# Cross attention, 16 heads, 512 queries on 1601 keys: the keys' maxima in four pieces of 402 in place of three of 512 and a rest, in another order of work

### What is the reference?

```python
q_ = (q @ Wq + bq).reshape(b, lq, 16, 16)
k_ = (ctx @ Wk + bk).reshape(b, lv, 16, 16)
v_ = (ctx @ Wv + bv).reshape(b, lv, 16, 16)
scores = jnp.einsum('bqhd,bkhd->bhqk', q_, k_) / 4
attn = softmax(scores)                      # over the 1601 keys
out = jnp.einsum('bhqk,bkhd->bqhd', attn, v_).reshape(b, lq, 256) @ Wo + bo
x = q + out
return (x - mean(x)) / sqrt(var(x) + 1e-5) * ln_g + ln_b
```

### What does the change do?

A unit's maxima become 64 items, each of 128 queries by 402 keys (398 computed and 395 read in the last), in place of 48 of 512 and four of rests; the `R` items go. The items are dealt out as two (even tile: 2, 1; odd tile: 2, 2, 1, 2) with a limit `due` that keeps them level with the tiles. The projection and output pieces of two tiles are issued in one place, behind the first score of the even tile, and ScalarE takes them there. The order of scores, items and products with the values changes too.

```diff
 def period(u):
 
 
-    items = []
-    for p in range(PAIRS):
-        items += [("Y", u, p, t, c, i) for t in range(QTILES) for c in range(WIDE) for i in range(2)]
-        items += [("R", u, p, 0), ("R", u, p, 1)]
-    return items
+    return [("Y", u, p, t, c, i)
+            for p in range(PAIRS) for t in range(QTILES) for c in range(QUARTERS) for i in range(2)]
 
 
 def is_last_maxima(it):
-    return it[0] == "R" and it[2:] == (PAIRS - 1, 1)
+    return it[0] == "Y" and it[2:] == (PAIRS - 1, QTILES - 1, QUARTERS - 1, 1)
 
 
 LAST_TURN = ("m", UNITS - 1)
...
 FIRST_VALUES, FIRST_MAXIMA = 3, 6
 
 
-GAPS = [(1, "extra", 2), (2, 1, 1, "extra", 1)]
+
+GAPS = [("extra", 2, 1), (2, 2, 1, 2)]
 
 
 PROJECT = ([(1 + m, ("pq", m)) for m in range(HALVES)]
...
         assert not later
         self.ahead = range(self.ahead.start, len(self.items))
         self.gaps = {}
+        ahead = self.taken
         for s in range(TILES):
             for k, what in enumerate(GAPS[s % 2]):
-                self.gaps[s, k] = self.extras(s) if what == "extra" else self.take_maxima(what)
+
+                due = ahead + 2 * ((s // 2 + 1) * len(period(0)) // KTILES)
+                self.gaps[s, k] = (self.extras(s) if what == "extra"
+                                   else self.take_maxima(max(0, min(what, due - self.taken))))
         self.ending = self.add([of_batch(it, BATCHES - 1) for _, it in ENDING])
         assert self.taken == len(maxima) and not self.owed
 
...
     def take_maxima(self, count):
 
         items = []
+        count = min(count, len(self.maxima) - self.taken)
         for it in self.maxima[self.taken:self.taken + count]:
             items.append(it)
             self.taken += 1
...
         b, at = divmod(s, IN_BATCH)
         items = []
         if b:
-            items += [of_batch(it, b - 1) for tile, it in ENDING if tile == at]
+            items += [of_batch(it, b - 1) for tile, it in ENDING if tile in (at, at + 1)]
         if b < BATCHES - 1:
-            items += [of_batch(it, b + 1) for tile, it in PROJECT if tile == at]
+            items += [of_batch(it, b + 1) for tile, it in PROJECT if tile in (at, at + 1)]
         return self.add(items)
 
 
...
 
             for s in range(0, TILES, 2):
                 exps(s, 0)
+                evacuate(s, 0)
                 exps(s, 1)
-                evacuate(s, 1)
                 exps(s, 2)
                 exps(s, 3)
                 copy_out(s - 1)
                 exps(s + 1, 0)
                 exps(s + 1, 1)
+                copy_out(s)
                 exps(s + 1, 2)
-                copy_out(s)
                 exps(s + 1, 3)
-                evacuate(s + 1, 3)
             copy_out(TILES - 1)
             for n in plan.ending:
                 if plan.items[n][0] in BY_ACT:
...
                 dve.wait_ge(item_made, n + 1)
                 if it[0] == "Y":
                     _, u, p, t, c, i = it
-                    dve.tensor_reduce(mx[u % 2][:, i, p, t, c:c + 1], bank, AX.X, ALU.max).then_inc(dve_took, 1)
-                elif it[0] == "R":
-                    _, u, p, i = it
-                    dve.tensor_reduce(mx[u % 2][:, i, p, :, WIDE],
-                                      bank[:, 0:QTILES * EVEN].rearrange("p (t k) -> p t k", t=QTILES)[:, :, 0:REST],
-                                      AX.X, ALU.max).then_inc(dve_took, 1)
+                    n = QUARTER if c < QUARTERS - 1 else LAST_QUARTER
+                    dve.tensor_reduce(mx[u % 2][:, i, p, t, c:c + 1], bank[:, 0:n], AX.X, ALU.max).then_inc(dve_took, 1)
                 elif it[0] == "m":
                     u = it[1]
                     if u >= 2:
...
 
                         pe.wait_ge(kq_loaded[g], 16 * KQ_DMAS * (b + (g > 0)))
                     rows = slice(TILE * i, TILE * i + PROD)
-                    mm = pe.matmul(bank, qrys[g][rows, p, t * P:(t + 1) * P],
-                                   keys[g][rows, p, c * BANK:(c + 1) * BANK], start=True, stop=True)
-                elif it[0] == "R":
-                    _, u, p, i = it
-                    g = u % GROUPS
-                    rows = slice(TILE * i, TILE * i + PROD)
-                    for t in range(QTILES):
-                        mm = pe.matmul(bank[:, t * EVEN:(t + 1) * EVEN], qrys[g][rows, p, t * P:(t + 1) * P],
-                                       keys[g][rows, p, WIDE * BANK:WIDE * BANK + EVEN], start=True, stop=True)
+                    n = min(QUARTER, KP - c * QUARTER)
+                    mm = pe.matmul(bank[:, 0:n], qrys[g][rows, p, t * P:(t + 1) * P],
+                                   keys[g][rows, p, c * QUARTER:c * QUARTER + n], start=True, stop=True)
                 elif it[0] == "m":
                     u = it[1]
                     pe.wait_ge(neg_ready, u + 1)
...
 
             for s in range(0, TILES, 2):
                 scores(s, 0)
-                scores(s, 1)
                 items(s, 0)
                 items(s, 1)
+                scores(s, 1)
                 scores(s, 2)
+                scores(s, 3)
                 items(s, 2)
-                scores(s, 3)
                 times_v(s - 1)
+                items(s + 1, 0)
                 scores(s + 1, 0)
-                items(s + 1, 0)
                 scores(s + 1, 1)
                 items(s + 1, 1)
-                scores(s + 1, 2)
                 times_v(s)
                 items(s + 1, 2)
+                scores(s + 1, 2)
+                items(s + 1, 3)
                 scores(s + 1, 3)
-                items(s + 1, 3)
-                items(s + 1, 4)
             times_v(TILES - 1)
             for n in plan.ending:
                 item(n)
```

More of the change, by code:

```diff
@@ L27 @@
 KTILES = FULL + 1
-WIDE = KEYS // BANK
-EVEN = REST + REST % 2
 KP = 1604
+QUARTER = 402
+QUARTERS = -(-KEYS // QUARTER)
+LAST_QUARTER = KEYS - (QUARTERS - 1) * QUARTER
 VW = HD + 1
 SCALE = 1.0 / HD ** 0.5
-assert QUERIES == BANK and KEYS == WIDE * BANK + REST and QTILES * EVEN <= BANK
+assert QUERIES == BANK and KEYS == FULL * P + REST and QUARTERS * QUARTER <= KP + 4 and QUARTER <= BANK
 HI, LO = 0, 1
@@ L215, in xattn_kernel @@
         probs = sb("probs", [P, PBUFS, GROUP * BANK], F32)
-        mx = [sb(f"mx{n}", [P, 2, PAIRS, QTILES, WIDE + 1], F32) for n in range(2)]
+        mx = [sb(f"mx{n}", [P, 2, PAIRS, QTILES, QUARTERS], F32) for n in range(2)]
         SHIFTS = 2 * PAIRS * QTILES
```

### Where does the old version spend its time?

The page is one execution under the profiler, slowest core; times in us unless marked ns, Lnnn a source line. Parts: engine busy times, 40 slices in busy tenths (PEclk is TensorE's granted clock), DMA queues, the critical chain, the costliest instruction groups (busy, mean ns, idle before and its releaser), DMA issues.

```text
span 1345.2 us, 22565 instructions
## 1 busy us (share of the span) xinstructions
PE 1285.2 (96%) x8500; PEld 604.1 (45%) x8500; DVE 1091.0 (81%) x1975; ACT 983.7 (73%) x1908; POOL 404.3 (30%) x334
## 2 busy tenths in 40 slices
PE   5789999999999999999999999999999999999996
PEld 4544454444544454444544444444544445434322
DVE  4578888898888978889788987889888987899912
ACT  4107878778787777777787787877777777877884
POOL 4225010815044330725017140443307260203100
PEclk8559999999999999999999999999999999999998
DMA  5745573723737245452828337372555417280000
GB/s 140 173 137 128 138 130 113 150 91 88 140 104 152 86 103 151 95 114 81 147 96 157 105 79 152 90 143 97 104 139 107 86 33 147 96 161 13 21 1 16
DMA packets 50109, 144.83 MB, mean 108 GB/s; under 512 B 14448, under 2 KB 17008, under 8 KB 50000
## 3 DMA queue, kind: packets, MB, share of 16 engines
q1 hardware_dynamic: 34912, 102.30, 34.2%
q0 software_dynamic: 14832, 40.27, 11.9%
q10 hardware_dynamic: 256, 0.82, 0.4%
HBM read 87.83 MB, written 53.35 MB: 105 GB/s over the span
## 4 chain that ended last, share of the span: by engine, by line
PE 90%; DVE 3%; ACT 3%; DMA 2%; SPq 1%; issue 1%; POOL 0%; DVEq 0%; POOLq 0%
PE psum L985 30%; PE psum L970 22%; PE psum L890 17%; PE psum L931 6%; PE psum L921 6%; PE psum L897 2%; PE psum L951 2%; ACT probs L705 2%; DVE mx L782 2%; PE psum L911 2%; PE psum L938 1%; DMA ctx_in<-in_ctxT 1%; DMA qrys<-negT 1%; SPq L400 1%; PE psum L945 1%
## 5 line engine op out<-in xcount | busy, mean ns | idle before, releaser
L782 DVE TENSOR_REDUCE mx<-psum 128x1 f32<-128x512 f32 x1536 | 970.8, 683 | 155.5 <-PE psum L890 152.7
L705 ACT ACTIVATE probs<-psum 128x512 f32<-128x512 f32 (+1 forms) x1664 | 881.1, 600 | 236.4 <-PE psum L970 214.7
L970 PE MATMUL psum<-qrys,keys 50*128 50x512 f32 (+1 forms) x1664 | 597.3, 446 | 18.2 <-ACT probs L705 12.2
L890 PE MATMUL psum<-keys,qrys 48*128 48x512 f32 x1536 | 546.4, 450 | 11.4 <-DMA keys<-whole 9.5
L985 PE MATMUL psum<-probs,vals 128*17 128x512 f32 (+1 forms) x3328 | 438.8, 599 | 0.7 <-ACT probs L705 0.7
L970 PEld LDWEIGHTS psum<-qrys,keys 50*128 50x128 f32 (+1 forms) x1664 | 265.9, 181 | 277.3 <-ACT probs L705 252.3
L890 PEld LDWEIGHTS psum<-keys,qrys 48*128 48x128 f32 x1536 | 247.5, 190 | 207.8 <-DVE mx L782 161.0
L515 POOL TENSOR_TENSOR high<-whole,zero 128x1604 fp32r<-128x1604 f32 (+1 forms) x21 | 53.2, 2535 | 482.8 <-ACT whole L661 459.3
L985 PEld LDWEIGHTS psum<-probs,vals 128*17 128x17 f32 (+1 forms) x3328 | 55.1, 95 | 128.6 <-issue 112.7
L545 POOL TENSOR_TENSOR rstd<-mv,eps 128x1 f32<-128x1 f32 x32 | 6.0, 188 | 308.4 <-DVE mv L831 308.4
L921 PE MATMUL psum<-ctxT,wparts 128*128 128x402 f32 (+1 forms) x384 | 93.0, 382 | 4.2 <-DVE ctxT L754 4.2
(11 more groups left out here) (75 smaller groups left out, 547.0 us busy)
## 6 DMA issues: line engine op xcount, KB each, us to landing
keys<-kparts SPq DMA_DIRECT2D x62, 401.0 KB, 8.7
vunits<-v_stage SPq DMA_DIRECT2D x8, 1768.0 KB, 6.1
vals<-vunits SPq DMA_DIRECT2D x32, 442.0 KB, 4.9
ctx_in<-in_ctxT SPq DMA_DIRECT2D x8, 1604.0 KB, 7.2
keys<-kparts SPq DMA_DIRECT2D x62, 200.5 KB, 7.3
kparts<-high POOLq DMA_DIRECT2D x14, 802.0 KB, 8.1
kparts<-whole POOLq DMA_DIRECT2D x14, 802.0 KB, 10.1
qrys<-qparts SPq DMA_DIRECT2D x62, 128.0 KB, 8.9
```

The source lines that it names most:

```text
L705: act.activation(probs[0:rows, s % PBUFS, h * BANK:(h + 1) * BANK], s_bank[n % SBANKS][0:rows, :], ACT.Exp, scale=SCALE).then_inc(probs_re ...
L782: dve.tensor_reduce(mx[u % 2][:, i, p, t, c:c + 1], bank, AX.X, ALU.max).then_inc(dve_took, 1)
L890: mm = pe.matmul(bank, qrys[g][rows, p, t * P:(t + 1) * P], keys[g][rows, p, c * BANK:(c + 1) * BANK], start=True, stop=True)
L970: pe.matmul(s_bank[n % SBANKS][0:w, :], keys[g][rows, p, kt * P:kt * P + w], qrys[g][rows, p, :], start=True, stop=True).then_inc(scores_r ...
```

### How long did it take before?

| what | value |
|---|---|
| time, median of 3 runs | 1345.56 us (1344.44 to 1349.12) |
| the profiled execution: its time, its span | 1347.03 us, 1345.2 us |
| TensorE matmul (PE) busy in the span | 1285.2 us, 96% |
| VectorE (DVE) busy | 1091.0 us, 81% |
| ScalarE (ACT) busy | 983.7 us, 73% |
| GpSimd (POOL) busy | 404.3 us, 30% |
| PE, DVE, ACT busy in the stretch 700 to 1000 us | 296.85, 258.53, 233.63 of 300 us |
| mean granted TensorE clock in that stretch | 1.00 |

### What was expected?

The prediction took three engines to be close together where the change acts and priced TensorE and VectorE separately. Its sum was 1345.6 + 20 (VectorE) - 5 (TensorE) = about 1360 us, range 1322 to 1392 us, chance of slower 0.52.

### Faster or slower?

Run time went up by 1.3%.

The changed kernel took 1367.58 us (median of 4 runs, 1363.11 to 1370.78) beside 1347.34 us for the kernel before (4 runs): ratio 1.0134, 95% interval 1.0071 to 1.0196. The profiled executions have spans of 1361.3 and 1345.2 us, 16.1 us apart. Single executions of the kernel before took up to 1363.4 us too, at a mean granted TensorE clock of 0.954, where those near 1346 us had 0.97 to 0.98.

The account below looks back on a forecast made before the run.

Parts of the forecast that it names:

- +20 us for VectorE: Maxima: 2048 replacing 1536 + 128 add 41 us of VectorE busy time; about half counted on the path, +20 us.
- -5 us for TensorE: Matmuls of the maxima: 215 us before, 193 to 246 us after, so -22 to +31 us; -5 us taken.
- nothing for the order: New order and joined projection pieces change which of ScalarE's exponentials TensorE waits for; no net time put on them.
- the price at the lower end: TensorE's maxima matmuls: if time goes with columns, 1024 pairs cost 193 us (0.188 us each), the -22 us end.
- the weight loads: TensorE's maxima matmuls: if weight loads, as many and as wide as before, set the pace, 246 us, the +31 us end.

### Why the number was right and the reasons mostly were not

The forecast was 1360 us (1322 to 1392), slower; the kernel took 1367.6 us beside 1347.3 us before. Its sum was +20 us for VectorE, -5 us for TensorE, and nothing for the order.

**The main cause is the new order of the scores, the term that was set to zero.** Between two products with the values TensorE made five scores and then three; now it makes six and then two, and they share three banks, which ScalarE frees one exponential (about 0.51 us) at a time. The stretch with six takes 2.58 us, where that with five took 2.13 us with maxima in it and 2.10 us without any; the other stretch gives back only 0.09 us with maxima and 0.24 us without. So a pair of tiles takes 5.36 us in place of 5.00 us wherever no projection work fills the wait, and a unit of the last batch, at full clock in both kernels, 37.5 us in place of 36.0 us. Other kernels tell the order from the rest. The kernel before with the new order in its last 16 tiles alone, where no maxima are left, took 4.98 us a pair there in place of 4.73 us, and 1350.4 us in all, 4.4 us more than the kernel before beside it. With the new order and joined places but the old maxima, the kernel took 1389.2 us, 3.2% more than before, and a middle batch 158.2 us, where the kernel before takes 156.2 us and the whole change 157.1 us; and since undoing the joining alone made the changed kernel slower still (1390.9 us), it is the order that loses. With the old order but the pieces of 402, the stretch with five scores took 2.09 us. Two attempts to mend the order show the limits of what is known: with scores first behind each product, still six in a row, the pair took 5.43 us; with five and three, the long stretch fell to 2.30 us, but five maxima then met four banks in the short one and the pair took 5.76 us. A five-and-three split in the new order that leaves the maxima alone was not tried.

**Most of the loss falls in the last batch.** Between the profiled executions it is 18.0 us there and 8.0 us in the batches before it, less 9.9 us at the start, which make the 16.1 us. The last batch has no projections, and about 31 us of it ran at half clock, against none before. By the pairs at either level (7.58 and 4.98 us) half clock loses 1 - 4.98 / 7.58 = 34%, so an estimate is 10 to 11 us for the clock and 7 to 8 us for the order at full clock. The forecast had no term for the clock. By this estimate the clock's loss at the end of these two executions about cancels its gain at the start (granted clock 0.84 in place of 0.73 up to the first output), so that what the order and VectorE cost remains. That the clock depends on what the last 16 tiles give TensorE to do is shown in part: with ten spare matmuls in each pair of them it stayed at 1.00 from 1300 to 1338 us, and the last unit took 34.8 us in place of 40.1 us. But with these tiles in the old order it fell as well, and the kernel took 1364.8 us; and with the old order throughout and the pieces of 402 alone about 48 us of the last batch ran at half clock, so the fall is not the new order's alone. In the changed kernel all but 3.4 us of it comes from 1292 us on, behind a wait of 1.15 us for VectorE's work on the last maxima; the kernel before waits 1.05 us there and keeps its clock. Why it falls stays open.

**VectorE, +20 us: too large by far.** The step priced 2048 maxima at 519 ns of busy time each, 41 us more than before in sum, and put half of it on the path. They took 1029.1 / 2048 = 502 ns, 7 us more in sum, and VectorE's whole busy time grew by 17.0 us. Leaving eight keys out of each maximum took those 17 us away again: a middle batch fell from 157.14 to 156.4 us, which is most of the 0.9 us that the change had added there; that is some 5 us over seven batches, less than a third of the 17 us. The last batch did not gain, and the kernel took 1365.9 us. That span and VectorE's busy time both grew by some 16 to 17 us invites the reading that VectorE set the pace throughout; the run refutes it, but for these 5 us.

**TensorE, -5 us between -22 and +31 us: the price at the lower end was right, but little of it reached the time.** A stretch with two pairs of maxima of 402 took 0.80 us in place of 0.90 us with 512, so 0.05 us less a pair: columns set the pace there, not the weight loads. The Trainium skill ("TensorE: Matmul & The Clock Gate", section "Wait — 56ns, not 53.3ns?") gives N / 2.4 GHz and about 2.5 ns from start to start at full clock, from which an estimate is 46 ns less for 110 columns; the trace agrees, with 0.05 us. In the new order, pieces of 402 instead of 512 and rests made a middle batch 1.06 us shorter (158.2 to 157.1 us), by estimate some 8 us over eight batches; the kernel fell from 1389.2 to 1367.6 us, but about half of what separates the two traces is the start, where the clock differed.

The gain belongs to the order and the dealing it was measured in: in the old order the same pieces, dealt 1, 2 and 2, 3, 1, 1, made the kernel 8.4% slower (1459.1 us), because five maxima then fell into the short stretch between two products, one more than there are banks, and it took 1.62 us in place of 0.90 us.

So VectorE's term was too large, the order's was set to nothing, the clock had none, and their sum came out near the measured time by chance.

### What carries over to other kernels?

Where scores pass through a few banks to another engine, count how many stand in a row between two long operations: here a sixth score on three banks cost 0.45 us, nearly a full exponential, and the shorter row of scores next to it paid back 0.09 to 0.24 us. Read that stretch with and without the other work in it; if it takes the same time, the other work is not what sets it. Count the other ring in the same way: five maxima on four banks in the short stretch cost some 0.7 us a pair. And look at the part of the kernel where filler work has run out: an order that is balanced with it can wait without it, and here the clock fell in that part too.

### What did the runs show of the hardware that was not expected?

TensorE's granted clock fell to half in the last batch of the changed kernel with no long pause. From about 1306 to 1326 us it was 0.50, while TensorE was busy for 18.94 of the 20 us from 1300 to 1320 us and its matmuls never waited more than 0.52 us; one wait of 1.15 us lies ahead, at 1291 us, just before a first fall from 1292 to 1299 us. The Trainium skill ("TensorE: Matmul & The Clock Gate", section "A second HAM failure mode: psum-queue depth-cycling") tells of a kernel whose short idle times between groups of matmuls, from cycling through PSUM banks, made the clock go back and forth between its two levels; this trace looks like it. No run here shows that the short waits are the cause: the kernel before waits about as long (up to 0.49 us) in its last batch, with its clock at 1.00. Ten more matmuls for each pair of tiles kept the clock at 1.00 from 1300 to 1338 us.

The same code starts at different speed: with the changed kernel's code up to tile 400, the first unit's output came at 129.95, 137.23 and 129.71 us, a spread larger than what all six middle batches together differ from before (4.7 us). The granted clock differs with it: up to that output 41, 68 and 44 us ran at half clock, and 75 us in the kernel before, whose first output came at 139.86 us. The middle batches, by contrast, mostly repeat within 0.1 us, and small effects were read from them.
